# Attention kernel: the weighing of a block moved behind the next slot's position pair, its copy, turn and division one slot later

### What is the reference?

```python
AC = jnp.einsum('bihd,bjhd->bhij', q + u, k)
BD = jnp.einsum('bihd,jhd->bhij', q + v, p)
BD = _relative_shift(BD)
attn = jax.nn.softmax((AC + BD) / math.sqrt(d), axis=-1)
out = jnp.einsum('bhij,bjhd->bihd', attn, val).reshape(b, s, d)
```

### What was edited?

In TensorE's program `weigh` moves from the end of a slot to the next slot, between the position pair and the content. `out_T`, `turn_out` and `norm` each move one slot on; within their slots they keep their places.

```diff
 VectorE:
                 for s in range(N + 4 + LAG + 4):
                     it, k = s // UNITS, s % UNITS
-                    if s >= 10 and s % 4 == 2 and (s - 10) // 4 < HEADS:
-                        norm((s - 10) // 4)
+                    if s >= 11 and s % 4 == 3 and (s - 11) // 4 < HEADS:
+                        norm((s - 11) // 4)
                     if s < N:
                         negate(s)
                         if s % 2:
...
-                    if s >= 8 and s % 4 == 0 and (s - 8) // 4 < HEADS:
-                        out_T((s - 8) // 4)
+                    if s >= 9 and s % 4 == 1 and (s - 9) // 4 < HEADS:
+                        out_T((s - 9) // 4)
 TensorE:
                     if k % 2 == 0 and EARLY + s // 2 < N // 2:
                         positions(EARLY + s // 2)
+                    if s >= 8 and s % 4 == 0 and (s - 8) // 4 < HEADS:
+                        weigh((s - 8) // 4)
                     if s < N:
                         content(s)
...
-                    if s >= 7 and s % 4 == 3 and (s - 7) // 4 < HEADS:
-                        weigh((s - 7) // 4)
-                    if s >= 9 and s % 4 == 1 and (s - 9) // 4 < HEADS:
-                        turn_out((s - 9) // 4)
+                    if s >= 10 and s % 4 == 2 and (s - 10) // 4 < HEADS:
+                        turn_out((s - 10) // 4)
```

### What does the profiler show before the change?

The page is one execution under the profiler, slowest core; times in us unless marked ns, Lnnn a source line. Parts: engine busy times, 40 slices in busy tenths (PEclk is TensorE's granted clock), DMA queues, the critical chain, the costliest instruction groups (busy, mean ns, idle before and its releaser), DMA issues. The chain is left out here.

```text
span 779.6 us, 16576 instructions
## 1 busy us (share of the span) xinstructions
PE 701.8 (90%) x5740; PEld 516.3 (66%) x5740; DVE 609.1 (78%) x1487; ACT 567.6 (73%) x868; POOL 347.6 (45%) x350
## 2 busy tenths in 40 slices
PE   5549899999999999999999676999699999999993
PEld 3226567666666666666677534888577888888882
DVE  6537588887888887888888588888677888888887
ACT  4437588788788788788765347999478888888881
POOL 0307467766777766777778441222300222210200
PEclk9859899999999999999999978999869999999997
DMA  3299999999999999999992200000001010110001
GB/s 118 111 362 393 361 364 360 367 379 369 371 376 365 367 368 378 370 371 358 373 350 83 83 0 1 2 0 1 1 1 28 0 28 27 27 27 27 0 1 54
DMA packets 34129, 148.55 MB, mean 191 GB/s; under 512 B 5851, under 2 KB 13327, under 8 KB 17679
## 3 DMA queue, kind: packets, MB, share of 16 engines
q1 hardware_dynamic: 23743, 79.52, 26.6%
q10 hardware_dynamic: 10320, 68.16, 23.9%
HBM read 75.17 MB, written 72.49 MB: 189 GB/s over the span
## 5 line engine op out<-in xcount | busy, mean ns | idle before, releaser
L364 POOL TENSOR_SCALAR neg<-neg,nmax 128x512 f32<-128x512 f32 x128 | 215.1, 1680 | 128.0 <-DVE nmax L489 125.1
L489 DVE CUSTOM_DVE_ANT_0 neg<-psum,bd 128x512 f32<-128x512 f32 x256 | 174.9, 689 | 77.3 <-PE psum L573 70.5
L416 ACT ACTIVATE staged<-psum 128x1024 f32<-128x1024 f32 x121 | 124.3, 1028 | 76.3 <-PE psum L561 60.2
L423 ACT ACTIVATE probT<-psum 128x512 f32<-128x512 f32 x256 | 151.9, 594 | 22.3 <-PE psum L581 19.8
L581 PE MATMUL psum<-ident,neg 128*128 128x128 f32 x1024 | 155.3, 275 | 1.3 <-POOL neg L364 1.3
L581 PEld LDWEIGHTS psum<-ident,neg 128*128 128x128 f32 x1024 | 127.9, 141 | 32.3 <-issue 11.1
L573 PE MATMUL psum<-ksz,qus 128*128 128x512 f32 x256 | 141.8, 555 | 3.6 <-DVE nmax L489 3.6
L1258 DVE TENSOR_TENSOR hl<-hf,hh 128x512 fp32r<-128x512 f32 x128 | 93.0, 758 | 22.1 <-ACT hh L1214 22.1
L1210 ACT ACTIVATE hf<-psum,b 128x512 f32<-128x512 f32 x128 | 88.6, 692 | 22.7 <-PE psum L1353 13.6
L1214 ACT ACTIVATE hh<-psum,b 128x512 fp32r<-128x512 f32 x128 | 87.6, 684 | 0.0
L561 PE MATMUL psum<-pos,qvs 32*128 32x512 f32 x256 | 65.6, 521 | 18.4 <-ACT staged L416 12.4
(11 more groups left out here) (169 smaller groups left out, 1184.2 us busy)
## 6 DMA issues: line engine op xcount, KB each, us to landing
bd_rows<-staged SPq DMA_DIRECT2D x64, 1026.0 KB, 5.6
bd<-bd_rows ACTq DMA_DIRECT2D x64, 1024.0 KB, 6.8
bd_rows<-staged SPq DMA_DIRECT2D x64, 64.1 KB, 5.5
w<-in_w SPq DMA_DIRECT2D x16, 256.0 KB, 3.0
out<-final SPq DMA_DIRECT2D x4, 256.0 KB, 2.0
wst<-in_wst SPq DMA_DIRECT2D x1, 520.0 KB, 6.3
xr<-in_x ACTq DMA_DIRECT2D x2, 256.0 KB, 4.6
xr<-in_x SPq DMA_DIRECT2D x2, 256.0 KB, 4.3
```

What stands on the lines that cost most here:

```text
L364: pool.tensor_scalar(neg[:, n % NEGS, :], neg[:, n % NEGS, :], nmax[:, n % NEGS:n % NEGS + 1], None, ALU.subtract).then_inc(s_sub, 1)
L416: act.activation(staged[:, 2 * hp:2 * hp + 2, r, 1:ROW], psD, ACT.Copy).then_inc(s_row, 1)
L423: act.activation(probT[:, blk % 2, n % 4, :, :], psT[n % 2].rearrange("p (j i) -> p j i", j=QB), ACT.Exp, scale=-1.0).then_inc(s_exp, 1)
L489: v.tensor_tensor_reduce(neg[:, n % NEGS, :], psA[n % 2], bd[:, h % RING, n % QB, :], -SCALE, HUGE, ALU.add, ALU.min, nmax[:, n % NEGS:n % ...
```

### How fast was the old version?

| | |
|---|---|
| time, median of 3 | 782.57 us (781.09 to 784.92) |
| profiled execution: its own time, span | 781.69 us, 779.6 us |
| TensorE matmul busy | 701.8 us (90%) |
| VectorE busy | 609.1 us (78%) |
| ScalarE busy | 567.6 us (73%) |
| GpSimd busy | 347.6 us (45%) |
| 200 to 300 us: TensorE, VectorE, ScalarE, GpSimd busy | 98.85, 81.08, 79.80, 71.11 us |
| 200 to 300 us: granted TensorE clock, DMA share | 1.00, 0.97 |

### What happened to the run time?

New time over old: 1.0141, so slower.

The changed kernel takes 793.08 us (792.5 to 794.21) against 782.61 us before: a ratio of 1.0141, 95% interval 1.0118 to 1.0164. It is 1.4% slower. In the profiled execution the span goes from 779.6 to 790.4 us.

What follows compares the result with a forecast made beforehand. The prediction took TensorE to set the pace. It added 11.0 us (29 position or query blocks) and 1.1 us (15 key blocks), less 2.4 us (about 16 without a stack): +9.7 us, so 792 us, range 780 to 798.

Steps and rivals of the forecast that it cites:

- TensorE sets the pace: Attention stage: TensorE's matmuls 99% busy, VectorE 81%; DMA engines busy 97% of the time, but no wait ends on a transfer.
- Gain of 0.15 us per block by covering the wait for the probabilities: TensorE: positions placed first cover the weighing's 0.31 us wait; about 16 blocks without a stack gain 2.4 us in all.
- The division behind the stack delays the weighing: Weighing waits for VectorE's division: 0.38 us longer in 29 position or query blocks, 0.07 us lost in 15 key blocks.
- The same for the position block, +0.38 us: Block with position stack: the weighing waits for the division behind the stack, content coming at 207.90 instead of 207.52 us.
- The sum: Whole kernel: +11.0 + 1.1 - 2.4 = +9.7 us, giving 792 us; chance of slower 0.72.
- The other way, 773 us: VectorE reaches the division earlier as content comes earlier: all 64 blocks gain 0.15 us, 773 us; chance of faster 0.15.

### Why was the prediction right?

**The main cause.** The changed kernel is 1.4% slower, 793.08 against 782.61 us (792 were predicted), because of two new waits on TensorE. Both come from the stack, a write of 0.75 to 1.15 us on VectorE that three of every four blocks have (a block is one head of one batch). On VectorE the division now stands behind the stack; on TensorE the position pair, which reads the position stack, now stands ahead of the weighing. The weighing waits for the division in the blocks with a key or query stack (+0.10 and +0.44 us a block). In the block with a position stack the position pair waits for the stack (+0.53 us). The block without a stack gains 0.24 us: nothing new waits there. With the division put back ahead of the stack and the position operand made one block earlier, everything else as changed, the kernel took 774.61 us, 1.1% faster than before: the two waits are the whole loss, and more.

**TensorE sets the pace.** Right. Between 200 and 300 us it was matmul-busy 98.85 us of 100 before, 94.91 after, and 100.00 with both waits gone. In the blocks with a stack the block times follow its waits to a few hundredths of a microsecond.

**Gain of 0.15 us per block by covering the wait for the probabilities.** Right where nothing else binds. Before, the idle gaps ahead of weighing, positions and content were 0.31 + 0.20 + 0.25 = 0.76 us; after, in the block without a stack, the gaps ahead of positions, weighing and content are 0.17 + 0.24 + 0.20 = 0.61 us. With the weighing moved alone, key and query blocks went from 6.05 to 5.91 us. In the block without a stack the prediction was too low: 0.24 us instead of 0.15. With the weighing moved alone it gained 0.13 there, so about 0.11 comes from the copy, turn and division one slot on. That the turn no longer waits for the copy in that block is the likely reason; it was not isolated. The weight loads' gaps of 0.17 to 0.25 us stay where the tile of the array changes (32 rows for positions, 32 columns for weighing, all of it for content). The Trainium skill, in TensorEngine Tiling (Array Packing), Key Properties, says that a change of tiling mode drains TensorE. The trace agrees in part: from content to turn, without a change of tile, most loads show no gap, but the content behind a projection and the turn behind that content show one of 0.24 us each, with no change of tile either.

**The division behind the stack delays the weighing.** Right for the key and query blocks, in place and nearly in size: +0.07 and +0.38 us were predicted, +0.10 and +0.44 measured. In the query block the division ended at 223.69 and the weighing's load started at 223.81, so 0.12 us behind it, where the prediction reckoned 0.05; that is about the difference. With the division put ahead of the stack both blocks fell to 5.92 us.

**The same for the position block, +0.38 us.** Wrong as to the wait that ends last, and too small in size (+0.53 measured). The position pair at the start of the weighing's new slot opens new operands and waits for the `qvs` stack. Before the change the weighing of 1.01 us stood in front of it and hid that. The stack ended at 210.71, the pair started at 210.76, and the weighing had nothing left to wait for. The prediction read what the weighing now waits for later, but not what the instruction that moved up now waits for earlier. Without this wait the division would still have taken its share: with the operand made one block early alone, the block that took over the stack cost 6.51 us, about 0.46 more than a block with a stack before, and the whole kernel took 790.73 us.

**The sum.** +9.7 us were predicted and +10.5 measured. That the two lie so close is partly luck. The terms' errors partly cancel: the position blocks lost 0.15 us more each, the blocks without a stack gained 0.09 more. In the regular stretch of twelve iterations the predicted terms make +7.8 us where +9.3 were measured; the blocks outside it and the tail, which the prediction did not treat apart, added 1.5 us of the span where its terms have 1.9.

**The other way, 773 us if the division came early enough for all 64 blocks to gain 0.15 us.** It did not come early enough, but the price was right: with both waits removed the kernel took 774.61 us, with the DMA share at 1.00 and no wait on a transfer between 200 and 400 us. The division alone would not have given that: put back ahead of the stack by itself, it left the pair's wait, and the kernel took 785.16 us.

**Reading the wait by name.** In the query block of the changed kernel the weighing has two names for its wait: its load waits 0.80 us "for ACT probT", its matmul 0.51 us "for DVE attn". The exponentials it needs were done about 0.9 us earlier; the division had ended 0.12 us before the load. The second name is the true one: with the division put ahead of the stack this block fell from 6.49 to 5.92 us. The Trainium skill, in Perfetto Trace Analysis, Identifying Dependency Chains, says that an instruction waiting on several engines may have extra semaphore instructions put in front of it. That the two records of one weighing name different engines fits this, though no run here shows those semaphore instructions' part.

### What carries over to other kernels?

Moving an instruction back in an engine's program moves others up: check what each of these waits for in its new place, not only what the moved one waits for. Before shifting a dependent chain by a slot, look at what already stands in that slot on the other engine, since short work (0.39 us here) behind a long one (1.1 us) inherits its end. Two waits that bind in the same block must be removed together: here the two edits gave 2.4 and 7.9 us apart and 18.5 together.

### What did the runs show that was not expected?

A DMA share of 0.97 at 369 GB/s was no ceiling. With both waits removed the same stage moved 381 GB/s at a share of 1.00, and no engine's wait ended on a transfer there. Whether the share of 1.00 is one, no run shows.

On VectorE the next operation starts before the recorded end of the one ahead: with the weighing moved alone, the stack runs from 230.80 to 231.91, the next negation starts at 231.75, and the position pair on TensorE starts only at 231.97. The waiter on the other engine went by the end here, so an estimate that takes the next start for the end comes out 0.16 us short. The expectation for that run's position block, 6.56 us where 6.72 were measured, comes out of the kernel before's rows just so: with the pair 0.05 us behind 206.53, where the next negation started, and not behind the stack's end at 206.70. The Trainium skill, in Perfetto Trace Analysis, Summary: the profiler window per engine type, says that VectorE's record runs until its write is acknowledged; the 0.16 us of overlap agree with that.
